# Message-passing GNN kernel: gathers for a step's first three chunks and its first edge loads issued at the end of the step ahead, first round reordered, 53 instead of 128 columns in the last GCN group

## What was changed

- Gathers. In each message step GpSimd issues at the end twelve more gathers, into the slots of chunks 0 to 2 of the step that follows, and that step issues none for them. They read `early_table`, which holds the product rows of nodes 0 to 2943 (a row of zeros for the others, and a part of zeros for the pass that follows none), stored block by block beside `src_table`. They wait for the stores of those 23 blocks.
- The rows of the last two node blocks, which these gathers leave out, are added by TensorE: six bf16 matmuls of 512 columns for each of the three chunks, of one-hot matrices (built once, in the first step) with the split rows (four VectorE operations behind each step but the last).
- Edge loads. The edge features and destinations of the first four chunks are loaded at the end of the step ahead.
- First round. VectorE prepares two chunks before the iterations and two inside the first; TensorE begins chunk 0 before its releases of other engines.
- Setup. Zeros are stored to `early_table` in DRAM (5888 rows of 512 bytes and one more), and the first indices are read transposed, element by element.
- GCN. The last group works on its 53 real columns instead of 128.

```diff
 CWIN = 44
 DENSE_MAX = 120
 LAG = 3
+EARLY = 3
 EPS = 1e-5
...
+    TAIL = BLOCKS - 2
+    LOW = TAIL * P
...
+        early_table = nc.dram_tensor("early_table", [1 + 2 * LOW, P], F32).ap()
+        head_short = nc.dram_tensor("head_short", [EARLY * TPC, P], I16).ap()
...
+        head_rows = sb("head_rows", [EARLY * TPC, P], I32)
+        head_rows_s = sb("head_rows_s", [EARLY * TPC, P], I16)
+        head_low = sb("head_low", [P, EARLY * TPC])
+        head_row = sb("head_row", [P, EARLY * TPC])
+        early_idx = sb("early_idx", [P, EARLY * TPC], I32)
+        early_off = sb("early_off", [P, 1])
+        tail_node = sb("tail_node", [P, 2])
...
+        prep_bf = prep[:, :, :].rearrange("p v t -> p (v t)").bitcast(BF16)
+        spare_bf = wide[:, COLS:].bitcast(BF16)
+        HEAD = EARLY * CHUNK
+        tail_onehots = [prep_bf[:, 0:HEAD], spare_bf[:, 0:HEAD]]
+        tail_parts = [prep_bf[:, HEAD + v * 6 * P:HEAD + (v + 1) * 6 * P].rearrange("p (b s f) -> p b s f", b=2, s=3)
+                      for v in range(2)]
+        head_bc = part_left[:, :, :].rearrange("p s n -> p (s n)").bitcast(I16)[:, 0:HEAD]
...
@@ -583,6 +614,11 @@
                 assert len(small) == WEIGHT_LOADS
                 for to, frm in small:
                     sp.dma_start(to, frm).then_inc(loaded, 16)
+                with nc.allow_non_contiguous_dma(reason="the first indices, edge by edge"):
+                    sp.dma_start(head_rows[:, :], src_pt[:, 0:EARLY * TPC].rearrange("p t -> t p")).then_inc(head_in, 16)
+                sp.dma_start(early_table[0:1, :], x_nm[P - 1:P, FULL, :]).then_inc(stored, 16)
+                sp.dma_start(early_table[1:1 + LOW, :].rearrange("(q p) f -> p q f", p=P // 2),
+                             x_nm[P // 2:P, FULL, :].unsqueeze(1).to_broadcast([P // 2, 2 * TAIL, P])).then_inc(stored, 16)
                 sp.wait_ge(pool_done, 11)
                 for dst_table in dst_tables:
...
-                sp.wait_ge(stored, 48)
+                sp.wait_ge(head_ready, 1)
+                sp.dma_start(head_short, head_rows_s[:, :]).then_inc(stored, 16)
+                sp.wait_ge(stored, 96)
             @block.scalar
...
                     dve.wait_ge(loaded, 16 * WEIGHT_LOADS)
+                    dve.wait_ge(head_in, 16)
+                    dve.tensor_copy(head_rows_s[:, :], head_rows[:, :]).then_inc(head_ready, 1)
                     for part in range(3):
...
+            def real(n):
+                b, nb = GROUPS[n]
+                return min(nb * P, N - b * P)
+            def real_cols(n):
+                b = GROUPS[n][0]
+                return slice(b * P, b * P + real(n))
             @block.tensor
             def _(pe):
                 def rows_out(l, n):
@@ -1095,8 +1144,7 @@
                         pe.wait_ge(block_ready[g % 2], (g + 1) // 2)
                 def product(l, s, part, m):
-                    g, ng = GROUPS[m]
-                    return pe.matmul(bank[m][:, 0:ng * P], parts[:, s, part, :], count_bufs[(l * BLOCKS + s) % 3][:, cols(g, ng)],
+                    return pe.matmul(bank[m][:, 0:real(m)], parts[:, s, part, :], count_bufs[(l * BLOCKS + s) % 3][:, real_cols(m)],
...
                 def relu(l, n):
-                    b, nb = GROUPS[n]
                     act.wait_ge(evacuated, l * NG + n + 1)
-                    act.activation(h_fm[:, cols(b, nb)], h_fm[:, cols(b, nb)], ACT.Relu, bias=bg[:, l:l + 1]).then_inc(relued, 1)
+                    act.activation(h_fm[:, real_cols(n)], h_fm[:, real_cols(n)], ACT.Relu, bias=bg[:, l:l + 1]).then_inc(relued, 1)
                 first_part(0, 0)
                 second_part(0, 0)
...
                 def evacuate(l, n):
-                    b, nb = GROUPS[n]
                     dve.wait_ge(counted, l * NG + n + 1)
                     if l == 0:
                         dve.wait_ge(spread, 2 * n + 2)
-                    dve.tensor_tensor(h_fm[:, cols(b, nb)], bank[n][:, 0:nb * P], dinv[:, cols(b, nb)],
+                    dve.tensor_tensor(h_fm[:, real_cols(n)], bank[n][:, 0:real(n)], dinv[:, real_cols(n)],
                                       ALU.mult).then_inc(evacuated, 1)
                 def scale(l, n):
-                    b, nb = GROUPS[n]
                     dve.wait_ge(relued, l * NG + n + 1)
-                    dve.tensor_tensor(h_fm[:, cols(b, nb)], h_fm[:, cols(b, nb)], dinv[:, cols(b, nb)], ALU.mult).then_inc(scaled, 1)
+                    dve.tensor_tensor(h_fm[:, real_cols(n)], h_fm[:, real_cols(n)], dinv[:, real_cols(n)], ALU.mult).then_inc(scaled, 1)
                 scale_rows(0)
...
+            early = EARLY if s else 0
+            fetched = 1 if s else 0
...
                             dve.tensor_copy(idx[:, k * TPC:(k + 1) * TPC], src_of).then_inc(idx_ready, 1)
+                        def early_indices():
+                            at = early_off[:, 0:1] if s == 1 else float((old if last_step else new) * LOW)
+                            dve.scalar_tensor_tensor(out=early_idx[:, :], in0=head_low[:, :], scalar=at, in1=head_row[:, :],
+                                                     op0=ALU.mult, op1=ALU.add).then_inc(early_ready, 1)
+                        def tail_onehot():
+                            link = Chain(dve, tail_setup)
+                            link(dve.tensor_copy(head_row[:, :], src_sb[:, 0:EARLY * TPC]))
+                            link(dve.tensor_scalar(head_low[:, :], head_row[:, :], float(LOW), None, ALU.is_lt))
+                            link(dve.scalar_tensor_tensor(out=head_row[:, :], in0=head_row[:, :], scalar=1.0, in1=head_low[:, :],
+                                                          op0=ALU.add, op1=ALU.mult))
+                            early_indices()
+                            dve.wait_ge(head_spread, 16)
+                            for b in range(2):
+                                link(dve.tensor_scalar(tail_node[:, b:b + 1], part_iota[:, :], float(LOW + b * P), None, ALU.add))
+                                dve.tensor_scalar(tail_onehots[b], head_bc, tail_node[:, b:b + 1], None, ALU.is_equal)
                         def windows():
                             link = Chain(dve, dve_done)
...
                             link(dve.tensor_scalar(off, off, float(WIN), None, ALU.add))
+                            if s == 1:
+                                link(dve.scalar_tensor_tensor(out=early_off[:, :], in0=late[:, :], scalar=-float(WIN), in1=off,
+                                                              op0=ALU.mult, op1=ALU.add))
+                                link(dve.tensor_scalar(early_off[:, :], early_off[:, :], 0.0, float(LOW), ALU.is_lt, ALU.mult))
+                            if s:
...
                                 ALU.is_equal).then_inc(onehot_ready, 1)
-                            dve.wait_ge(dst_bc_in[k], 16 * (i + 1))
+                            if not fetched or later(i):
+                                dve.wait_ge(dst_bc_in[k], 16 * (i + 1 - fetched))
                             dve.tensor_scalar(onehot_t[:, k, :], dst_bc[:, k, :], win_node[:, bass.ds(i * SLOTS + k, 1)],
                                               None, ALU.is_equal).then_inc(onehot_t_ready, 1)
...
                                     indices(i + 1, k)
+                                if not later(i) and k < 2:
+                                    prepare(0, 2 + k)
                                 if k == 0 and n is not None:
                                     hidden_of(n)
...
                                     normalise(n)
+                            if s == 0 and isinstance(i, int) and i == 1:
+                                tail_onehot()
                             if n is not None and not last_step:
                                 parts_of(n)
+                        def tail_parts_of():
+                            link = Chain(dve, tail_split)
+                            to, left = tail_parts[new], dst_left[:, :, :]
+                            dve.wait_ge(src_rows_out, TAIL + 1)
+                            dve.wait_ge(third_parts, TAIL + 1)
+                            link(dve.tensor_copy(to[:, :, 0, :], src_rows[:, :, :]))
+                            link(dve.tensor_tensor(left, src_rows[:, :, :], to[:, :, 0, :], ALU.subtract))
+                            link(dve.tensor_copy(to[:, :, 1, :], left))
+                            dve.tensor_tensor(to[:, :, 2, :], left, to[:, :, 1, :], ALU.subtract)
                         windows()
-                        for k in range(SLOTS):
+                        for k in range(2):
                             prepare(0, k)
                         iterations(dve, iteration)
                         hidden_of(TAIL)
@@ -1686,31 +1773,57 @@
                         keep(TAIL)
                         if not last_step:
                             parts_of(TAIL)
+                            tail_parts_of()
                     @block.gpsimd
                     def _(pool):
```

(92 more changed lines are left out.)

## What the kernel has to compute

```python
# x: (3125, 128) f32; src, dst: 53125 edges, sorted by dst; edge_attr: (53125, 32)
def gcn_layer(x, W, b):                      # three of them, with relu between
    h = x @ W
    deg = zeros(n).at[dst].add(1.0) + 1.0
    dinv = rsqrt(deg)
    msg = h[src] * (dinv[src] * dinv[dst])[:, None]
    return zeros_like(h).at[dst].add(msg) + h * (dinv * dinv)[:, None] + b

h = relu(layernorm(x))
x = x + gcn_3_layers(h)
h = relu(layernorm(x))
for _ in range(3):                           # STEPS, "message steps"
    m = mlp3(concat[h[src], h[dst], edge_attr], msg_w, msg_b)
    agg = segment_sum(m, dst)
    h = layernorm(h + mlp3(concat[h, agg], upd_w, upd_b)) * ln_g + ln_b
return x + h
```

## Where the time went without the edit

| | us |
|---|---|
| median of three runs | 2322.24 |
| lowest, highest | 2319.47, 2324.62 |
| the profiled execution, its own time | 2317.74 |
| its span in the profile | 2316.1 |
| TensorE busy in the span | 1861.4 (80%) |
| VectorE | 1158.5 (50%) |
| ScalarE | 770.2 (33%) |
| GpSimd | 1397.7 (60%) |
| of which 1248 gathers | 1186.5 |

### Its profile

One profiled execution on the slowest core, in us unless ns is written; L12 is line 12 of the kernel. 1 busy time (PEld: TensorE's weight loads), 2 busy tenths in 40 slices (PEclk: granted clock), 3 DMA queues, 4 the chain that ended last, 5 costly groups with the idle time before them and its releaser, 6 DMA issues. The chain is left out here.

```text
span 2316.1 us, 45415 instructions
## 1 busy us (share of the span) xinstructions
PE 1861.4 (80%) x11073; PEld 1406.4 (61%) x11073; DVE 1158.5 (50%) x3554; ACT 770.2 (33%) x1495; POOL 1397.7 (60%) x1436
## 2 busy tenths in 40 slices
PE   3566689999858888888867888788885988887886
PEld 2343334445447767776755777676774777676775
DVE  7999976444333444444442444444442344444443
ACT  7888844444331222222221222222221111111111
POOL 1333344333047777777747777777773777777774
PEclk8999899999967798888886888888885777888777
DMA  2000035442044554555424555455453444545542
GB/s 61 0 0 0 0 93 118 117 118 51 1 133 119 126 135 123 132 132 132 127 77 122 128 132 132 127 129 130 127 126 77 121 121 125 130 121 127 127 123 66
DMA packets 231862, 236.80 MB, mean 102 GB/s; under 512 B 77378, under 2 KB 198668, under 8 KB 231796
## 3 DMA queue, kind: packets, MB, share of 16 engines
q1 hardware_dynamic: 191860, 154.12, 25.1%
q0 software_dynamic: 39936, 81.87, 15.3%
HBM read 201.32 MB, written 34.51 MB: 102 GB/s over the span
## 5 line engine op out<-in xcount | busy, mean ns | idle before, releaser
L1698 POOL DMA_INDIRECT shared<-src_table,idx x1248 | 1186.5, 951 | 442.7 <-issue 381.2
L1747 ACT ACTIVATE shared<-bank,b_col 128x512 f32<-128x512 f32 x312 | 214.3, 687 | 875.6 <-PE bank L1842 872.0
L1842 PE MATMUL bank<-ident,shared 128*128 128x128 f32 x1248 | 286.9, 324 | 197.1 <-DMA shared<-src_table,idx 194.3
L1851 PE MATMUL bank<-w,shared 128*128 128x128 f32 x2496 | 427.3, 327 | 2.6 <-ACT shared L1747 2.6
L1861 PEld LDWEIGHTS bank<-shared 128*128 128x128 f32 x2496 | 397.0, 241 | 35.0 <-issue 18.7
L1861 PE MATMUL bank<-shared 128*128 128x39 f32 x2496 | 391.3, 317 | 25.0 <-DVE shared L1551 18.2
L1842 PEld LDWEIGHTS bank<-ident,shared 128*128 128x128 f32 x1248 | 192.3, 162 | 347.9 <-DMA shared<-src_table,idx 271.0
L1851 PEld LDWEIGHTS bank<-w,shared 128*128 128x128 f32 x2496 | 388.8, 237 | 3.6 <-issue 3.6
L1551 DVE TENSOR_TENSOR shared<-bank,b_neg 128x512 f32<-128x512 f32 x312 | 215.2, 690 | 234.1 <-PE bank L1851 232.3
L1835 PE MATMUL bank<-shared,w1c_pair 96*128 96x512 bf16 x624 | 224.6, 447 | 40.1 <-DMA shared<-edge_table 39.3
L1515 DVE COPY idx<-src_sb 128x4 int32 (+1 forms) x312 | 61.2, 197 | 368.7 <-PE bank L1842 357.0
(11 more groups left out here) (219 smaller groups left out, 2062.1 us busy)
## 6 DMA issues: line engine op xcount, KB each, us to landing
shared<-edge_table SPq DMA_DIRECT2D x312, 192.0 KB
shared<-dst_short SPq DMA_DIRECT2D x312, 117.0 KB
shared<-src_table,idx POOLq DMA_INDIRECT x1248
edge_table<-x_nm SPq DMA_DIRECT2D x104, 128.0 KB, 2.4
shared<-dst_table SPq DMA_DIRECT2D x312, 29.2 KB
x_nm<-in_edge_q SPq DMA_DIRECT2D x13, 512.0 KB, 3.6
edge_table<-x_nm SPq DMA_DIRECT2D x104, 64.0 KB, 1.9
dst_table<-shared SPq DMA_DIRECT2D x47, 96.0 KB
```

What stands on the lines that cost most here:

```text
L1698: pool.indirect_dma_start(out=rows[:, j, :], out_offset=None, in_=src_old, in_offset=bass.IndirectOffsetOnAxis(ap=idx[:, j:j + 1].bitcast( ...
L1747: act.activation(r1[:, k % 2, :], z[k % 2][:, :], ACT.Relu, bias=b1_col[:, 0:1]).then_inc(relu1_done, 1)
L1842: ins = pe.matmul(z[k % 2][:, t * P:(t + 1) * P], rows[:, k * TPC + t, :], ident[:, :], start=False, stop=(t == TPC - 1), is_transpose=True)
L1851: ins = pe.matmul(y[k % 2][:, t * P:(t + 1) * P], r1[:, k % 2, t * P:(t + 1) * P], w2[:, :], start=True, stop=True)
```

## Expected

The prediction took GpSimd's gathers to bound the message steps. Its terms, -30 (gathers) + 6 (waits, later start) - 6 (GCN) + 3 (setup), gave -27 us, so 2295 us, between 2286 and 2307 us.

## Measured

New time over old: 0.9851, so faster.

| | before | after |
|---|---|---|
| median of four runs, us | 2323.0 | 2287.44 |
| lowest, highest, us | 2319.47, 2324.62 | 2286.59, 2287.69 |
| ratio | | 0.9851, 95% interval 0.9836 to 0.9866 |
| the profiled execution, its own time, us | 2317.74 | 2287.69 |
| its span, us | 2316.1 | 2285.9 |

The kernel is 35.6 us faster by the medians. The spans of the two profiled executions are only 30.2 us apart, because the profiled one of before took 2317.74 us, less than any of its four timed runs. What follows accounts for the 30.2 us of the traces.

What follows compares the result with a forecast made beforehand.

Steps and rivals of the forecast that it cites:

- twelve gathers fewer on GpSimd: Two later message steps: each begins with 15.0 us less for GpSimd, at 1.25 us a gather, 30 us saved in all.
- Moving the gathers into the gap between two steps: End of a step: twelve gathers, 15.0 us, land by 1216, before the last dst_table store lands; free, 1 to 2 us spare.
- 1 us for each of two steps for a later start: Start of both later steps: 1 us more per step, on top of 2 us of slot waits; together 6 us back.
- GpSimd was to wait 2 us in the first round: First round of both later steps: GpSimd waits 0 to 4 us for slots 1 to 3, taken as 2 us each.
- 3 us for each of two chunks at the low clock: First round, TensorE: six extra matmuls at 0.5 us per 512 columns cost chunks 1 and 2 about 3 us each.
- The early edge loads were held to help only TensorE's start: Start of a step: loading edges early helps only TensorE's start, which makes the effect small; no separate size given.
- GCN was to save 6 us: GCN, TensorE busy 214 of 220 us: 75 fewer columns in 225 matmuls, about 0.03 us each, 7 us, taken as 6.
- Setup was to cost 3 us: Setup: VectorE's wait for the 3 MB of zeros and the single elements, and a later end, may cost 3 us.

## Afterwards

### Why the forecast had the direction right and the size too small

The main cause is the one forecast: twelve gathers fewer on GpSimd in each of two steps that GpSimd bounds. A gather costs GpSimd 1.25 us from start to start, and 416 of them took 520.4 to 522.2 us of a step; with 404 a step takes 504.8 to 506.4 us. With the early gathers taken out again and all the rest of the change left in, the kernel took 2319.11 us, 0.9994 of before, against 2289.22 us with them, and both later steps went back to 519.5 and 520.6 us. Of the 30.2 us between the two traces, the two steps make 17.4 + 14.2 = 31.6 us, and the other terms nearly cancel: 4.4 us more in the two gaps and 0.5 us in the first step, 2.1 us less before the first step, where GCN and setup lie, and 1.4 us less behind the last gather.

Point by point:

- Moving the gathers into the gap between two steps was said to be free, with 1 to 2 us to spare, as they would have landed before the last store of the step's other chain, the update of the last node blocks, had landed. They did so in every gap, yet the move is not always free, and this step of the forecast failed in half of the gaps. It left out that GpSimd, behind the landing of its last early gather, still spends 2.0 to 3.0 us in a DRAIN before it reaches the barrier that ends the step. In the gaps in which TensorE's granted clock was 0.50 (1.2 GHz) over the first 12 us the other chain took 28.6 to 29.1 us to its last store, and nothing was lost. Where it was 1.00 (2.4 GHz) the chain took 21.7 to 22.2 us, and the next step began 1.0 to 2.3 us later than the 4.6 us behind that store which hold elsewhere. Both traces of the changed kernel have one such gap, 1.0 us lost in one and 2.0 us in the other. With the gathers left out the gap at the full clock was 26.8 us, and with them 27.3 to 29.0 us. The forecast had 1 us for each of two steps for a later start, so the size of this is covered by a term meant for something else.
- GpSimd was to wait 2 us in the first round of each of two steps for the slots 1 to 3, 4 us in all, because TensorE's extra matmuls would cost 3 us for each of two chunks at the low clock. This step of the forecast failed, and it is most of the miss. GpSimd waited for no slot but 0, and there at most 0.5 us. The first reason is time in hand. GpSimd comes to a new slot every 5.0 us, and in the changed kernel's two traces the new indices of slot 1 were in place 2.8 to 4.5 us before it came. The second is a price set too high: the six matmuls took 2.5 us from start to start at the granted clock of 0.50 (chunk 0 of the second step), and for chunk 1 1.3 to 1.9 us, as the clock rose. By an estimate from these numbers, with 3 us for chunk 1 slot 1 would still have been in time, so the clock alone does not explain that the wait stayed away.
- The clock did rise early. TensorE is busy without a break from 1223.65 us, as the one-hot matmuls of chunk 0 and the edge matmuls wait for no load of this step, and the granted clock is 1.00 from between 1227 and 1228 us on; before, it was busy 3.02 and 2.14 us of two stretches of 4 us, and the clock stayed at 0.50 in both. In the steps that began with early gathers and early edge loads the clock rose 2.1 to 5.4 us behind the first gather, six times; in the kernel before and in the one without the early gathers 16 to 26 us behind it, four times. The Trainium skill ("TensorE: Matmul & The Clock Gate", "Part 1: The HAM clock gate") says that the low clock is the default state and that activity releases the full one. By that rule the trace agrees: TensorE's work without a break came before the high clock. Whether the extra matmuls or the slots filled in advance did more for it was not separated.
- The early edge loads were held to help only TensorE's start. That was wrong too. With three slots filled in advance, GpSimd has a single slot to fill and needs slot 0 back 5.0 us after its first gather. With the loads at the start of the step again, it waited 3.7 us (3.4 us more than its usual 0.3) in the second step and 3.4 us in the third, and each took 3.0 to 3.4 us more. So the two parts of the change hang together. In a kernel without the early gathers the loads show no gain clear of the scatter (steps of 519.5 and 520.6 us with them, of 522.2 and 520.6 us in the kernel before); in one with them they are worth 6.4 us by the traces, of which the medians show 3.5 us.
- GCN was to save 6 us, from 0.03 us for each of 225 matmuls by scaling the columns. It saved 4.1 us between the two traces and 3.6 us with the columns alone changed; over all traces the stretch took 322.9 to 324.8 us with 53 columns and 328.1 to 328.9 us with 128, so 3.3 to 6.0 us are saved, 15 to 27 ns for each. The Trainium skill ("TensorE: Matmul & The Clock Gate", "Wait — 56ns, not 53.3ns?") gives the time from start to start of matmuls back to back at the full clock as the columns over 2.4 GHz and about 2.5 ns, and never under 25 ns. By that it would be 56 and 25 ns, an estimate of 7 us in all. The measurement here, with a weight load for every matmul (1676 loads for 1675 matmuls in the stretch), is below that and decides. Why the rest isn't gained was not tested.
- Setup was to cost 3 us for the zeros and the transposed indices. It cost 2.2 us between the two traces, and 0.9 to 2.7 us in the five traces with this setup against the one of before.

Put together with the measured sizes, 31.6 us from the steps and 3 to 6 from GCN, with 2 back in setup and 1 behind the early gathers, are 32 to 34 us; the medians say 35.6 us in one comparison and 30.2 us in the other. The forecast of 27 us is too small mainly by the 4 us of waits for slots that did not come. What the new order of the first round is worth by itself was not tested.

For the rest, the gaps between steps make single traces differ by up to 7 us, with TensorE's clock at the end of a step, in kernels with and without the early gathers alike. What decides which clock a step's end meets stays open. So does whether the change makes the low one more frequent: it was met in four of the ten gaps of kernels with parts of the change, and in none of the two of the kernel before, of which there is a single trace.

### What to carry to other kernels

Where one engine's issue rate bounds a loop and the engine stands still between two passes of it, take the work that depends least on the pass's last results into the gap, and patch what is missing with an engine that has time; the saving is the number of operations moved times their distance from start to start. Then look at the buffer that the engine wants first in the new pass: by filling buffers ahead you also move forward the moment at which it needs one back, and what must be loaded for that has to come forward too. Before extra work is priced as a wait, ask by when its result is needed: here even the forecast's 3 us for the extra matmuls would have fallen into time in hand. Count in the gap not only the moved work and its landing, but what its engine still does before the barrier. And don't read a change of a few microseconds between two traces as an effect until the clock in that stretch is compared.

### What the runs showed of the hardware beyond the expected

- The twelve early gathers ran at the same 1.25 us from start to start as all others (13.7 to 13.9 us from the first to the last of twelve), though the early edge loads and the table stores shared the DMA engines with them, at 199 and 231 GB/s around them. The issue on GpSimd, not the transfer, sets their pace.
- The same chain of work at the end of a step, from the last gather to the last store, took 21.7 to 22.2 us where TensorE's granted clock was 1.00 over the first 12 us, and 28.6 to 29.1 us where it was 0.50. No edit of the kernel goes with it: both cases stand in one and the same trace, with and without early gathers. That the clock is the cause is argued from this; no run changed the clock alone.
- GpSimd's DRAIN behind its last early gather took 3.0 us at the end of the first step and 2.0 us at the end of the second, in all four traces with early gathers, though the gather had landed before. It set the end of the step four times of eight.
